# Latent attention with the values' product turned round: probabilities stationary, 65 columns, division on VectorE

### What does this kernel compute?

```python
c_q = x @ W_DQ
Q = concatenate([c_q @ W_UQ, rope(c_q @ W_QR)])          # 16 heads of 64 + 32
c_kv = x @ W_DKV
K = concatenate([c_kv @ W_UK, rope(x @ W_KR)])
V = c_kv @ W_UV
scores = clip(einsum('bhqd,bhkd->bhqk', Q, K), -80, 80)
scores = where(causal, scores, -inf)
weights = softmax(scores / sqrt(96))
attn = einsum('bhqk,bhkd->bhqd', weights, V)
return attn @ W_O
# x: (8, 4096, 1024); around it: x = x + attention(layernorm(x)), and the other three parts
```

### What was edited?

The product with the values is turned round. `pt` is now stationary, in pieces of 128 keys by 128 queries, and 65 columns move: 64 of values and one of ones. A full unit has eight such products (4 pieces of queries, 2 heads) for two before. Queries lie on the partitions of the result, and banks 4 and 5 hold two pieces of queries each, 2 heads of 65 columns to a piece. VectorE takes the reciprocals of the sums and multiplies straight from the banks into `atn`, for each bank as soon as it is complete; the copy, the logarithms, the exponential that inverts and GpSimd's product are gone. `atn` is stored by query, and the first feed-forward part loads it with the transposing load that the second one used already. `pt` has 10 buffers, not 6.

```diff
-    aD = dscr("aD", [NP, 128, S])
+    aD = dscr("aD", [S, D])
...
-        pt = [put("pt%d" % i, 1024, BF16) for i in range(6)]
-        accs = [put("accs%d" % i, 1024, F32) for i in range(2)]
+        pt = [put("pt%d" % i, 1024, BF16) for i in range(10)]
...
-                else:
-                    e.dma_start(out=att[a][:].rearrange("p (r j) -> p r j", r=8),
-                                in_=src[:, :, c * 512:c * 512 + 512].rearrange("r p j -> p r j")
-                                ).then_inc(sem["att_ld%d" % a], 16)
+                for t in range(4):
+                    e.dma_start_transpose(
+                        out=att[a][:].rearrange("p (r j) -> p r j", r=8)[:, :, t * 128:t * 128 + 128],
+                        in_=src[c * 512 + t * 128:c * 512 + t * 128 + 128, :]).then_inc(sem["att_ld%d" % a], 16)
...
-                e.wait_ge(sem["atn_sb"], 2 * (n + 1))
-                e.dma_start(out=aD[p, :, c * 512:c * 512 + 512], in_=atn[n % 2][:]
+                e.wait_ge(sem["acc_sb"], 2 * (n + 1))
+                e.dma_start(out=aD[c * 512:c * 512 + 512, p * 128:p * 128 + 128].rearrange("(t q) f -> q t f", t=4),
+                            in_=atn[n % 2][:].rearrange("p (t f) -> p t f", t=4)
                             ).then_inc(sem["atn_st%d" % (n % 2)], 16)
...
-                        if n:
-                            e.wait_ge(sem["acc_sb"], n)
-                    o = max(0, u - 4 * c) * 128
                     vo = u * 384 + (p % 2) * 192
-                    for h in range(2):
-                        ins = e.matmul(bank(4 + h, o, 512), VB[p // 2 % 2][:, vo + h * 64:vo + h * 64 + 128],
-                                       pt[(g - LAG) % 6][:, h * 512 + o:h * 512 + 512],
-                                       start=(u == 0), stop=(u == nk - 1))
+                    for t in range(max(0, u - 4 * c), 4):
+                        if u == 0 and n and t % 2 == 0:
+                            e.wait_ge(sem["acc_sb"], 2 * n - 1 + t // 2)
+                        for h in range(2):
+                            o = t % 2 * 132 + h * 65
+                            ins = e.matmul(bank(4 + t // 2, o, o + 65),
+                                           pt[(g - LAG) % 10][:, h * 512 + t * 128:h * 512 + t * 128 + 128],
+                                           VB[p // 2 % 2][:, vo + h * 127:vo + h * 127 + 65],
+                                           start=(u == 0 and t % 2 == 0 and h == 0),
+                                           stop=(u == 4 * c + t and t % 2 == 1 and h == 1))
                     ins.then_inc(sem["pv_ps"], 1)
...
-                    if g >= 6:
-                        e.wait_ge(sem["pv_ps"], g - 5)
+                    if g >= 10:
+                        e.wait_ge(sem["pv_ps"], g - 9)
...
-                if g - LAG - 1 in ENDS:
-                    n = ENDS[g - LAG - 1]
-                    e.wait_ge(sem["acc_sb"], n + 1)
-                    if n:
-                        e.wait_ge(sem["atn_sb"], 2 * n)
-                    e.activation(out=lnd[0:64, :], in_=accs[n % 2][64:128, 0:512], func=AF.Ln)
-                    e.activation(out=lnd[64:128, :], in_=accs[n % 2][0:64, 512:1024],
-                                 func=AF.Ln).then_inc(sem["ln_sb"], 1)
-                    e.wait_ge(sem["ln_sb"], n + 1)
-                    e.activation(out=lnd[:], in_=lnd[:], func=AF.Exp, scale=-1.0).then_inc(sem["rec_sb"], 1)
...
+            def divide_half(n, hu, g):
+
+                b = (2 * n + hu) % 2
+                e.wait_ge(sem["pv_ps"], g + 1)
+                acc = bank(4 + hu, 0, 264).rearrange("p (t j) -> p t j", t=2)
+                r = reca[b][:].rearrange("p (t h) -> p t h", t=2)
+                e.reciprocal(out=r, in_=acc[:, :, 64:66]).then_inc(sem["rec_sb"], 1)
+                if hu == 0 and n >= 2:
+                    e.wait_ge(sem["atn_st%d" % (n % 2)], 16 * (n // 2))
+                e.wait_ge(sem["rec_sb"], 2 * n + hu + 1)
+                val = bank(4 + hu, 0, 264).rearrange("p (t h j) -> p t h j", t=2, h=2)[:, :, :, 0:64]
+                e.tensor_tensor(out=atn[n % 2][:, hu * 256:hu * 256 + 256].rearrange("p (t h j) -> p t h j", t=2, h=2),
+                                in0=val, in1=r.unsqueeze(3).to_broadcast([128, 2, 2, 64]),
+                                op=ALU.mult).then_inc(sem["acc_sb"], 1)
...
+                if g in ENDS:
+                    divide_half(ENDS[g], 0, g - 2)
                 if g - LAG + 2 in ENDS:
-                    n = ENDS[g - LAG + 2]
-                    e.wait_ge(sem["pv_ps"], g - LAG + 3)
-                    if n >= 2:
-                        e.wait_ge(sem["atn_sb"], 2 * (n - 1))
-                    e.tensor_copy(out=accs[n % 2][:], in_=psum[:, 2048:3072]).then_inc(sem["acc_sb"], 1)
+                    divide_half(ENDS[g - LAG + 2], 1, g - LAG + 2)
...
-                e.wait_ge(sem["rec_sb"], n + 1)
-                if n >= 2:
-                    e.wait_ge(sem["atn_st%d" % (n % 2)], 16 * (n // 2))
-                for h in range(2):
-                    hs = slice(h * 64, h * 64 + 64)
-                    e.tensor_tensor(out=atn[n % 2][hs, :], in0=accs[n % 2][hs, h * 512:h * 512 + 512],
-                                    in1=lnd[hs, :], op=ALU.mult).then_inc(sem["atn_sb"], 1)
```

More of the change, by code:

```diff
@@ L251, in build @@
         lnd_off = _[0]
-        lnd = put("lnd", 512, F32)
+        reca = [put("reca%d" % i, 4, F32) for i in range(2)]
         atn = [put("atn%d" % i, 512, BF16) for i in range(2)]
@@ L341, in build @@
              "k0_ps", "q0_ps", "v0_ps", "k0_sb", "q0_sb", "v0_sb", "k_ps", "q_ps", "v_ps", "k_sb", "q_sb", "v_sb")
-        sems("sc_ps", "ex_sb", "pt_rdy", "pv_ps", "acc_sb", "ln_sb", "rec_sb", "atn_sb", "atn_st0", "atn_st1")
+        sems("sc_ps", "ex_sb", "pt_rdy", "pv_ps", "acc_sb", "rec_sb", "atn_st0", "atn_st1")
         sems("att_ld0", "att_ld1", "att_ld2", "xr_ld0", "xr_ld1", "xr_ld2", "xf_ld0", "xf_ld1", "xf_ld2", "xf_ld3",
@@ L407, in att_count @@
         def att_count(k, c):
-            return sum(64 if x[0] else 16 for x in uses(aset, k, c) + [(k, c)])
+            return 64 * (len(uses(aset, k, c)) + 1)
         def x2_stored(e, j):
@@ L854, in ffn_pe @@
                     side += kind not in ("V1", "U2", "N", "T", "CM", "CN")
-            e.wait_ge(sem["acc_sb"], NPC)
+            e.wait_ge(sem["acc_sb"], 2 * NPC)
             drained.clear()
@@ L987, in scalar_program @@
                            in_=bank(b).rearrange("p (m x j) -> p m x j", m=4, x=2)).then_inc(sem["v0_sb"], 1)
-            for g in range(G + LAG + 2):
+            for g in range(G):
                 if g < G:
@@ L994, in scalar_program @@
                     e.wait_ge(sem["sc_ps"], g + 1)
-                    if g >= 6:
-                        e.wait_ge(sem["pv_ps"], g - 5)
-                    e.activation(out=pt[g % 6][:].rearrange("p (h j) -> p h j", h=2)[:, :, o:512],
+                    if g >= 10:
+                        e.wait_ge(sem["pv_ps"], g - 9)
+                    e.activation(out=pt[g % 10][:].rearrange("p (h j) -> p h j", h=2)[:, :, o:512],
                                  in_=psum[:, (g % 2) * 1024:(g % 2) * 1024 + 1024]
@@ L1204, in vector_program @@
                     o = max(0, u - 4 * c) * 128
-                    pg = pt[g % 6][:].rearrange("p (h j) -> p h j", h=2)
+                    pg = pt[g % 10][:].rearrange("p (h j) -> p h j", h=2)
                     e.wait_ge(sem["ex_sb"], g + 1)
@@ L1404, in gpsimd_program @@
                     weights("wo", "w_wo")
-                e.wait_ge(sem["rec_sb"], n + 1)
-                if n >= 2:
-                    e.wait_ge(sem["atn_st%d" % (n % 2)], 16 * (n // 2))
-                for h in range(2):
-                    hs = slice(h * 64, h * 64 + 64)
-                    e.tensor_tensor(out=atn[n % 2][hs, :], in0=accs[n % 2][hs, h * 512:h * 512 + 512],
-                                    in1=lnd[hs, :], op=ALU.mult).then_inc(sem["atn_sb"], 1)
-            e.wait_ge(sem["atn_sb"], 2 * NPC)
+            e.wait_ge(sem["acc_sb"], 2 * NPC)
             def unit_cols(b):
```

### Where does the old version spend its time?

How to read it: one execution, slowest core, us unless ns; L and a number is a source line. 1 busy time by engine, 2 the same in 40 slices (tenths; PEclk the granted TensorE clock), 3 DMA queues, 4 the chain that set the end, 5 groups by cost and what they waited for, 6 DMA issues and landing times.

```text
span 2712.6 us, 49110 instructions; the slowest of 8 cores (2700.2 to 2712.6 us)
## 1 busy us (share of the span) xinstructions
PE 2469.0 (91%) x13040; PEld 1092.9 (40%) x13040; DVE 1680.5 (62%) x4049; ACT 1976.7 (73%) x2708; POOL 638.5 (24%) x671
## 2 busy tenths in 40 slices
PE   5879889898988889888879999999999997899999
PEld 2433343333433334333324444444444443344443
DVE  5756676667666676666554757646777778345343
ACT  3579999999999999999954444547877885444545
POOL 3311111101011110112123423411111113444341
PEclk9999999999999999999999999999999998899999
DMA  9310000000000000005416554556788799734642
GB/s 229 106 25 7 9 7 7 9 7 10 5 9 9 7 9 5 11 7 95 122 32 122 154 163 143 155 142 102 143 143 142 145 157 170 148 101 117 156 113 90
DMA packets 400820, 225.94 MB, mean 83 GB/s; under 512 B 336560, under 2 KB 370224, under 8 KB 400432
## 3 DMA queue, kind: packets, MB, share of 16 engines
q1 hardware_dynamic: 394224, 200.78, 31.5%
q0 software_dynamic: 6336, 22.02, 4.9%
HBM read 99.80 MB, written 58.72 MB: 58 GB/s over the span
## 4 chain that ended last, share of the span: by engine, by line
PE 71%; ACT 12%; DVE 5%; issue 5%; DMA 3%; SPq 1%; POOL 1%; ACTq 0%; DVEq 0%; POOLq 0%
PE psum L745 13%; PE psum L782 12%; ACT pt L997 10%; PE psum L888 8%; PE psum L801 7%; PE psum L832 7%; PE psum L822 7%; PE psum L883 4%; PE psum L909 2%; PE psum L811 2%; PE psum L695 2%; PE psum L844 2%; DVE accs L1223 2%; PE psum L934 1%; DMA xa<-x 1%
## 5 line engine op out<-in xcount | busy, mean ns | idle before, releaser
L997 ACT ACTIVATE pt<-psum 128x1024 bf16<-128x1024 f32 (+3 forms) x1152 | 1042.5, 951 | 74.2 <-PE psum L745 62.3
L745 PE MATMUL psum<-QB,KB 128*128 128x512 bf16 (+3 forms) x2304 | 648.1, 363 | 89.4 <-ACT pt L997 78.4
L782 PE MATMUL psum<-pt,VB 128*128 128x512 bf16 (+3 forms) x2304 | 646.1, 362 | 63.8 <-DVE accs L1223 46.0
L1208 DVE TENSOR_SCALAR pt<-pt 128x1024 bf16<-128x1024 bf16 x896 | 421.9, 483 | 356.9 <-ACT pt L997 354.8
L1026 ACT ACTIVATE hid<-psum,b_s 128x512 bf16<-128x512 f32 x512 | 352.5, 689 | 357.1 <-PE psum L822 351.8
L1410 POOL TENSOR_TENSOR atn<-accs,lnd 64x512 bf16<-64x512 f32 x128 | 165.6, 1293 | 1072.6 <-ACT lnd L1010 1049.2
L745 PEld LDWEIGHTS psum<-QB,KB 128*128 128x128 bf16 x2304 | 182.9, 97 | 424.8 <-issue 348.0
L1097 ACT ACTIVATE pq<-psum,nmx 128x384 bf16<-128x384 f32 (+2 forms) x512 | 270.6, 571 | 110.1 <-DVE nmx L1317 105.7
L1317 DVE CUSTOM_DVE_ANT_0 psum<-psum,swab_s 128x384 f32<-128x384 f32 (+2 forms) x512 | 270.3, 570 | 128.7 <-PE psum L909 81.6
L782 PEld LDWEIGHTS psum<-pt,VB 128*128 128x128 bf16 x2304 | 216.3, 97 | 312.4 <-issue 113.6
L822 PE MATMUL psum<-pl,W_v 128*128 128x512 bf16 x1024 | 305.1, 380 | 2.2 <-DVE pl L1266 2.2
(11 more groups left out here) (107 smaller groups left out, 2758.6 us busy)
## 6 DMA issues: line engine op xcount, KB each, us to landing
xa<-x SPq DMA_DIRECT2D x32, 512.0 KB, 9.2
xr<-x SPq DMA_DIRECT2D x32, 512.0 KB, 9.5
x2D<-xr SPq DMA_DIRECT2D x32, 512.0 KB, 2.8
out<-xr SPq DMA_DIRECT2D x32, 512.0 KB, 2.6
xr<-x2D SPq DMA_DIRECT2D x28, 512.0 KB, 6.2
aD<-atn SPq DMA_DIRECT2D x64, 128.0 KB, 2.2
att<-aD SPq DMA_DIRECT2D x8, 1024.0 KB, 8.3
xnD<-xb SPq DMA_DIRECT2D x32, 256.0 KB, 2.1
```

The lines of the kernel that those rows point to most:

```text
L745: ins = e.matmul(bank((g % 2) * 2 + h, o, 512), KB[s][h][:, u * 128:u * 128 + 128], QB[s][h][:, c * 512 + o:c * 512 + 512], start=True, st ...
L782: ins = e.matmul(bank(4 + h, o, 512), VB[p // 2 % 2][:, vo + h * 64:vo + h * 64 + 128], pt[(g - LAG) % 6][:, h * 512 + o:h * 512 + 512], s ...
L997: e.activation(out=pt[g % 6][:].rearrange("p (h j) -> p h j", h=2)[:, :, o:512], in_=psum[:, (g % 2) * 1024:(g % 2) * 1024 + 1024] .rearra ...
L1208: e.tensor_scalar(out=pg, in0=pg, scalar1=P_HI, scalar2=P_LO, op0=ALU.min, op1=ALU.max).then_inc(sem["pt_rdy"], 1)
```

### How long did it take before?

| | before |
|---|---|
| median of 3 runs | 2719.61 us |
| the profiled execution | 2714.11 us, span 2712.6 us |
| TensorE busy | 2469.0 us (91%) |
| ScalarE busy | 1976.7 us (73%) |
| VectorE busy | 1680.5 us (62%) |
| GpSimd busy | 638.5 us (24%) |
| mean granted TensorE clock | 0.985 on the slowest core |

### What did the forecast say?

The prediction took ScalarE's exponentials to bound the latent attention, with TensorE waiting for them. Its terms, 121 + 13 + 20 - 15, made 139 us less; it predicted 2,578 us, 8 in 10 between 2,545 and 2,640.

### What happened to the run time?

Faster: a run takes 4.7% less time than it did.

The changed kernel took 2593.15 us (median of four runs: 2588.3, 2592.8, 2593.5 and 2872.8); the ratio to the kernel before is 0.9532, 95% interval 0.9504 to 0.9559, so about 127 us less of 2719.

The account below looks back on a forecast made before the run.

Parts of the forecast that it names:

- ScalarE sets the pace, so 121 us of logarithms and 13 of gaps come back in full: Latent attention: removing two logarithms and one exponential per block, 64 blocks, saves 121 us, plus 13 us of gaps.
- TensorE is filled less, and waits: Latent attention: exponentials fill 1042.5 of 1237 us on ScalarE; TensorE is filled less and waits for them.
- The value products at 0.03 us each, 0.24 us a unit for 0.43: Latent attention, TensorE: eight 65-column products at 0.03 us take 0.24 us a unit, replacing two that add 0.43 us.
- even at 0.05 us TensorE would only draw level: Latent attention: if the eight value products followed each other at 0.05 us, TensorE would only draw level.
- 20 us for the earlier release of the banks: Latent attention: division frees banks in halves of about 0.6 us, against 1.23 us for the copy of both; 20 us gained.
- 15 us for new stalls, in the diagonal units: Latent attention: 15 us taken back for new stalls, above all in diagonal units, with stationary loads growing from two to eight.
- The transposing loads cost nothing: First feed-forward stage: transposing loads of the attention, already used by the second, lie off TensorE's path; no cost.
- Eight stationary loads a unit hide: Latent attention, TensorE: the sum charges no full 0.097 us for each of a unit's eight stationary loads.
- the forecast's case of loads that don't hide: Latent attention: stationary loads cost 0.097 us each, 1.2 us a unit; 1,270 plus 110 us of projections; time about 2,860 us.

### Why was the prediction right in its time and wrong in its split?

The forecast was 2,578 us, 2,545 to 2,640; measured were 2593 us, 127 us less where 139 were forecast to go (121 + 13 + 20 - 15; from 2719.6 that is 2,581, so the forecast lies 3 us below its own sum). The main cause of the gain is that ScalarE and TensorE, which bind each other in the latent attention, were relieved together: without the logarithms alone the kernel before gains 54 us, and the changed kernel loses 40 us with 128 columns in each value product and 38 us with the banks released whole.

- **ScalarE sets the pace, so 121 us of logarithms and 13 of gaps come back in full.** This is the step that failed. ScalarE's instructions did vanish, but taken alone they brought 54 us (0.9803, 0.9775 to 0.9832), as ScalarE's idle time before the exponentials rose from 74.2 to 140.7 us. The logarithms stood before the fifth exponential of a block, where TensorE had just been held by the copy of the sums and its scores were late. They filled a wait that was there anyway: with them this exponential waited for no scores, without them it waited in all 56 such blocks, 44.5 us. In the changed kernel, which frees the banks in halves, it waited for scores in 18 blocks, 19.5 us; with both halves freed together in 52, 45.8 us. "TensorE is filled less, and waits" is an average. Put back into the changed kernel, whose banks come free earlier, the logarithms cost 103 us.
- **The value products at 0.03 us each, 0.24 us a unit for 0.43.** The size was right: 0.031 us. The worth was put at nothing, and "even at 0.05 us TensorE would only draw level" as harmless. With 128 columns (0.056 us) the kernel is 40 us slower. With the longer products a unit with half a projection keeps TensorE for 0.43 + 0.21 + 0.43 = 1.07 us, while exponentials can follow each other at 0.96; 432 of 1152 units are such. Over 480 units away from the blocks' ends the exponentials took 478.1 us before the change, 476.3 without the logarithms, 460.8 in the changed kernel and 480.4 with its products at 128 columns: there the length of the products sets the pace, and the logarithms make 2 us of difference.
- **20 us for the earlier release of the banks.** The direction was right, the size about half of what it is: with both halves divided at the end the kernel is 38 us slower, and TensorE waits 57.5 us for the division in place of 4.2. That is its worth with the logarithms gone; with them in place, which fill the same wait, it was not measured.
- **15 us for new stalls, in the diagonal units.** There was a new stall, but in the last pair of heads, and it cost the kernel about 8 us. The division waits for its buffer's store, and the stores stand in the queue behind loads for the next stage. GpSimd used to bear that wait (18.5 us) and held ScalarE for 0.6 us; on VectorE it holds the clipping, then TensorE, then the exponentials. With four buffers the last pair's waits are 4.6 us and not 17.0, and the attention ends 15 us earlier, of which about half is given back in the feed-forward part behind it.
- **The transposing loads cost nothing.** Wrong: with one plain load in place of four transposing ones the kernel takes 0.9466 of the time before, 18 us less than the changed kernel; of the 14 us between the profiled spans 12 lie behind the attention. How they slow the feed-forward part was not taken apart; VectorE's waits for the loads of `x` fall from 29.6 to 18.5 us without them.
- **Eight stationary loads a unit hide.** Right. Their records last 0.097 us, but eight starts fall within 0.4 us. With 128 columns, a whole release and plain loads the kernel with the turned product takes 0.9775 of the time before, the kernel before without logarithms 0.9803. (In the forecast's case of loads that don't hide, the 110 us of projections should be 432 times 0.21, so 91.)

The parts add up to 54 + 40 + 38 - 18 = 114 us, of 127. Of the 13 us left, 6 are an effect of the last three parts on each other, as together they make 66 us (0.9775 - 0.9532) and one by one 60; 8 are the difference between 0.9775 and 0.9803, which is within the intervals. An overestimate of 80 us for the logarithms was met by a term of 40 that was missing and one of 38 that stood at 20, 58 us together. That they nearly cancelled was luck.

The Trainium skill, in "TensorE: Matmul & The Clock Gate", section "Back-to-back issue gap", gives 128 / 2.4 + 2.5, so 56 ns, from one product of 128 columns to the next taken by itself, and about 81 ns in a stream of loads and products. With 128 columns this kernel's stream of such pairs went at 56 ns, the lower of the two, and with 65 columns at 31 ns. The same page's section "LDWEIGHTS (loading the stationary operand)" puts a load at columns / 1.2, so 107 ns for 128, by way of an estimate. The records here are 97 ns, and the loads overlap and set no pace at 31 ns a product.

### What carries over to other kernels?

Before counting removed work as gain, look at what the other engine does at that very place. The logarithms stood where TensorE was late in any case, and 121 us of them were worth 54. Where two engines hand each other tiles over a shallow ring, compare them unit by unit and not by their shares: 1.07 us against 0.96 in 432 of 1152 units made the length of the value products worth 40 us. When an operation moves to another engine, move its waits in mind too: a wait for a slow store that was free on GpSimd cost the attention up to 15 us on VectorE, and the kernel about 8, until there were more buffers. Free the accumulator in pieces when the next block fills it in the same order.

### What did the runs show of the hardware?

A load can hold the queue that issues it: four transposing ones took 26.3 us in the last pair of heads, while weights were being loaded, and 5.2 us in the first feed-forward part; a single plain load in the last pair took 12.5 us to issue once and 0.4 us once. A product with its own stationary load of 128 by 128 followed the last at 0.031 us with 65 columns and 0.056 us with 128, sustained over the eight products of a unit.
